# The final layer norm in tiles of 512 columns instead of 128

### What is the reference?

```python
def _layernorm(x, axis=-1, eps=1e-5):
    m = jnp.mean(x, axis=axis, keepdims=True)
    v = jnp.var(x, axis=axis, keepdims=True)
    return (x - m) / jnp.sqrt(v + eps)

x = L0_attn_x                                   # (4, 8192, 1024) float32
x = _layernorm(x + _L0_attn_ref(x, ...))        # linear attention block
x = _layernorm(x + _L0_ffn_ref(x, ...))         # 2 layers: local attention and gated MLP
return x
```

### What was edited?

The tile of the final stage is 512 columns wide instead of 128, in every buffer, operation and transfer of the stage, and there are OW // FT = 8 tiles instead of 32. The order of the operations and what they wait for stay as they were.

```diff
+        FT = 512
         with ExitStack() as es:
-            x1t = [self.sbuf(f"x1t{i}", (128, NCH, 128), BF16, es) for i in range(2)]
-            tsb = self.sbuf("fin_t", (128, NCH, 128), F32, es)
...
+            x1t = [self.sbuf(f"x1t{i}", (128, NCH, FT), BF16, es) for i in range(2)]
+            tsb = self.sbuf("fin_t", (128, NCH, FT), F32, es)
...
-            for ti in range(32):
-                col = HALO + 128 * ti
+            for ti in range(OW // FT):
+                col = HALO + FT * ti
                 sl = ti % 2
-                ld = s.dma("sync", x1t[sl][:, :, :], self.x1b[:, :, 128 * ti:128 * (ti + 1)],
+                ld = s.dma("sync", x1t[sl][:, :, :], self.x1b[:, :, FT * ti:FT * (ti + 1)],
                            dx1r[sl], deps=[t_norm[sl]] + (gate if ti < 2 else []))
...
                     mm = s.add("tensor", lambda t, c=c, st=(c == 0), sp=(c == NCH - 1): t.matmul(
-                        P[0][0:1, 0:128], sb["ones_col"][:, :], tsbb[:, c, :],
+                        P[0][0:1, 0:FT], sb["ones_col"][:, :], tsbb[:, c, :],
                         start=st, stop=sp), [tcb, t_rows] if c == 0 else [])
...
                 m1 = s.add("tensor", lambda t: t.matmul(
-                    P[2][:, 0:128], onesf[0:1, 0:128], frow[1][0:1, :],
+                    P[2][:, 0:FT], onesf[0:1, 0:128], frow[1][0:1, :],
                     start=True, stop=True), [r6, t_rep, t_of])
...
                 t_store[sl] = s.dma(
-                    "sync", self.outT.rearrange("(c p) t -> p c t", p=128)[:, :, 128 * ti:128 * (ti + 1)],
+                    "sync", self.outT.rearrange("(c p) t -> p c t", p=128)[:, :, FT * ti:FT * (ti + 1)],
                     of[sl][:, :, :], dout[sl], deps=[t_norm[sl]])
```

More of the change, by code:

```diff
@@ L1648, in build_final @@
         dx1r = [s.new_dma_sem(f"x1r{i}") for i in range(2)]
+        FT = 512
         with ExitStack() as es:
-            x1t = [self.sbuf(f"x1t{i}", (128, NCH, 128), BF16, es) for i in range(2)]
-            tsb = self.sbuf("fin_t", (128, NCH, 128), F32, es)
[L1652 to L1655, removed]
+            x1t = [self.sbuf(f"x1t{i}", (128, NCH, FT), BF16, es) for i in range(2)]
+            tsb = self.sbuf("fin_t", (128, NCH, FT), F32, es)
+            tsbb = self.sbuf("fin_tb", (128, NCH, FT), BF16, es)
+            tq = self.sbuf("fin_q", (128, NCH, FT), BF16, es)
+            of = [self.sbuf(f"fin_o{i}", (128, NCH, FT), F32, es) for i in range(2)]
+            frow = [self.sbuf(f"frow{i}", (1, FT), F32, es) for i in range(4)]
             onesf = self.sbuf("onesf_s", (1, 128), F32, es)
@@ L1665, in build_final @@
             t_rep = None
-            for ti in range(32):
-                col = HALO + 128 * ti
+            for ti in range(OW // FT):
+                col = HALO + FT * ti
                 sl = ti % 2
-                ld = s.dma("sync", x1t[sl][:, :, :], self.x1b[:, :, 128 * ti:128 * (ti + 1)],
+                ld = s.dma("sync", x1t[sl][:, :, :], self.x1b[:, :, FT * ti:FT * (ti + 1)],
                            dx1r[sl], deps=[t_norm[sl]] + (gate if ti < 2 else []))
                 ta = s.add("vector", lambda v, col=col, sl=sl: v.tensor_add(
-                    tsb[:, :, :], sb["X"][:, :, col:col + 128], x1t[sl][:, :, :]),
+                    tsb[:, :, :], sb["X"][:, :, col:col + FT], x1t[sl][:, :, :]),
                     [ld, t_sq] + (gate if ti == 0 else []))
@@ L1684, in build_final @@
                     mm = s.add("tensor", lambda t, c=c, st=(c == 0), sp=(c == NCH - 1): t.matmul(
-                        P[1][0:1, 0:128], sb["ones_col"][:, :], tq[:, c, :],
+                        P[1][0:1, 0:FT], sb["ones_col"][:, :], tq[:, c, :],
                         start=st, stop=sp), [t_sq] if c == 0 else [])
                 r1 = s.add("vector", lambda v: v.tensor_scalar(
-                    frow[0][0:1, :], P[0][0:1, 0:128], 1.0 / HID, None, ALU.mult), [mm])
+                    frow[0][0:1, :], P[0][0:1, 0:FT], 1.0 / HID, None, ALU.mult), [mm])
                 r2 = s.add("vector", lambda v: v.tensor_scalar(
-                    frow[1][0:1, :], P[1][0:1, 0:128], 1.0 / HID, None, ALU.mult), [r1])
+                    frow[1][0:1, :], P[1][0:1, 0:FT], 1.0 / HID, None, ALU.mult), [r1])
                 r3 = s.add("vector", lambda v: v.tensor_mul(
@@ L1702, in build_final @@
                 m1 = s.add("tensor", lambda t: t.matmul(
-                    P[2][:, 0:128], onesf[0:1, 0:128], frow[1][0:1, :],
+                    P[2][:, 0:FT], onesf[0:1, 0:128], frow[1][0:1, :],
                     start=True, stop=True), [r6, t_rep, t_of])
                 m2 = s.add("tensor", lambda t: t.matmul(
-                    P[3][:, 0:128], onesf[0:1, 0:128], frow[2][0:1, :],
+                    P[3][:, 0:FT], onesf[0:1, 0:128], frow[2][0:1, :],
                     start=True, stop=True), [r7])
@@ L1710, in build_final @@
                     of[sl][:, :, :], tsb[:, :, :],
-                    bass.AP(P[2], 0, [[512, 128], [0, NCH], [1, 128]]), ALU.mult),
+                    bass.AP(P[2], 0, [[512, 128], [0, NCH], [1, FT]]), ALU.mult),
                     [m1, t_store[sl]])
@@ L1715, in build_final @@
                     of[sl][:, :, :],
-                    bass.AP(P[3], 0, [[512, 128], [0, NCH], [1, 128]])), [n1, m2])
-                t_rep = m2
+                    bass.AP(P[3], 0, [[512, 128], [0, NCH], [1, FT]])), [n1, m2])
                 t_store[sl] = s.dma(
-                    "sync", self.outT.rearrange("(c p) t -> p c t", p=128)[:, :, 128 * ti:128 * (ti + 1)],
+                    "sync", self.outT.rearrange("(c p) t -> p c t", p=128)[:, :, FT * ti:FT * (ti + 1)],
                     of[sl][:, :, :], dout[sl], deps=[t_norm[sl]])
```

### What does the profiler show before the change?

One profiled execution on the slowest core, in us unless ns is written; L12 is line 12 of the kernel. 1 busy time (PEld: TensorE's weight loads), 2 busy tenths in 40 slices (PEclk: granted clock), 3 DMA queues, 4 the chain that ended last, 5 costly groups with the idle time before them and its releaser, 6 DMA issues.

```text
span 11238.2 us, 79571 instructions; the slowest of 8 cores (11134.5 to 11238.2 us)
## 1 busy us (share of the span) xinstructions
PE 6847.1 (61%) x28834; PEld 2962.9 (26%) x29322; DVE 2987.2 (27%) x4764; ACT 1633.3 (15%) x2817; POOL 159.4 (1%) x263
## 2 busy tenths in 40 slices
PE   0488655654555555557788875555555567779831
PEld 0133222221222222223233332222222223223311
DVE  0011144443333333321212212333333321221234
ACT  0001012111222222210011100222222200011100
POOL 1000000000000000000000000000000000000000
PEclk9979877776556555566789987556555566889955
DMA  9501300001000000001222222000000001223221
GB/s 118 61 1 14 40 0 7 12 8 23 2 1 1 1 2 1 0 15 23 58 72 62 58 75 69 2 1 1 2 1 1 0 19 23 64 69 77 60 60 50
DMA packets 602300, 325.73 MB, mean 29 GB/s; under 512 B 489212, under 2 KB 541036, under 8 KB 600384
## 3 DMA queue, kind: packets, MB, share of 16 engines
q0 software_dynamic: 75136, 112.27, 6.8%
q1 hardware_dynamic: 302720, 123.39, 4.3%
q10 hardware_dynamic: 224064, 84.96, 3.1%
HBM read 374.31 MB, written 59.77 MB: 39 GB/s over the span
## 4 chain that ended last, share of the span: by engine, by line
PE 51%; DVE 23%; issue 8%; DMA 7%; ACT 6%; another core or an unknown queue 4%; DVEq 1%; ACTq 0%; POOL 0%; SPq 0%; POOLq 0%
PE M0b L1562 6%; PE M1b L1562 5%; DMA w1g<-w1bf 3%; PE kps L492 3%; PE vps L503 3%; PE M0b L1622 2%; PE M1b L1622 2%; PE p2b L767 2%; DMA w2b<-w2bf 2%; PE p2b L639 1%; PE L0b L1138 1%; PE L0b L1232 1%; ACT pt L1246 1%; DMA x1t<-x1b 1%
## 5 line engine op out<-in xcount | busy, mean ns | idle before, releaser
L1562 PE MATMUL M0b<-xt,w1a 128*128 128x512 bf16 (+1 forms) x1709 | 449.4, 411 | 101.4 <-DVE xt L1521 70.6
L492 PE MATMUL kps<-WkSb,X_g 128*128 128x512 bf16 x616 | 190.1, 463 | 431.8 <-DMA WvSb<-Wv 422.4
L1562 PE MATMUL M0b<-xt,w1g 128*128 128x512 bf16 (+1 forms) x1726 | 417.5, 387 | 53.2 <-DMA w1g<-w1bf 50.1
L1622 PE MATMUL M0b<-hbuf,w2b 128*128 128x512 bf16 (+1 forms) x1728 | 393.3, 385 | 64.8 <-DMA w2b<-w2bf 39.5
L1562 PE MATMUL M1b<-xt,w1a 128*128 128x512 bf16 x1365 | 378.4, 424 | 87.1 <-DVE xt L1521 57.8
L1595 DVE SCALAR_TENSOR_TENSOR hbuf<-M0b,gout 128x512 bf16<-128x512 f32 x220 | 143.4, 652 | 1017.0 <-ACT gout L1587 1005.6
L1622 PE MATMUL M1b<-hbuf,w2b 128*128 128x512 bf16 x1380 | 333.5, 397 | 40.8 <-DMA w2b<-w2bf 21.8
L1562 PE MATMUL M1b<-xt,w1g 128*128 128x512 bf16 x1381 | 340.4, 389 | 22.8 <-DMA w1g<-w1bf 19.1
L1595 DVE SCALAR_TENSOR_TENSOR hbuf<-M1b,gout 128x512 bf16<-128x512 f32 x176 | 121.7, 692 | 834.2 <-ACT gout L1587 825.0
L1246 ACT ACTIVATE pt<-L0b,mrowH 128x512 bf16<-128x512 f32 (+1 forms) x320 | 213.1, 669 | 674.2 <-PE L0b L1243 577.8
L1246 ACT ACTIVATE pt<-L1b,mrowH 128x512 bf16<-128x512 f32 (+1 forms) x320 | 213.3, 669 | 623.3 <-PE L1b L1243 525.5
(11 more groups left out here) (372 smaller groups left out, 10984.5 us busy)
## 6 DMA issues: line engine op xcount, KB each, us to landing
w1a<-w1bf SPq DMA_DIRECT2D x198, 256.0 KB, 3.2
w1g<-w1bf ACTq DMA_DIRECT2D x198, 256.0 KB, 3.4
w2b<-w2bf SPq DMA_DIRECT2D x144, 256.0 KB, 3.0
w2b<-w2bf POOLq DMA_DIRECT2D x126, 256.0 KB, 2.9
w2b<-w2bf ACTq DMA_DIRECT2D x126, 256.0 KB, 2.7
w1bf<-w POOLq DMA_DIRECT2D x8, 2816.0 KB, 207.6
outT<-fin_o SPq DMA_DIRECT2D x32, 512.0 KB, 3.5
w2bf<-w POOLq DMA_DIRECT2D x8, 1408.0 KB, 276.8
```

The lines of the kernel that those rows point to most:

```text
L492: mm = s.add("tensor", lambda t, c=c, half=half, xs=xsl, st=(c == 0): t.matmul(kps[half][:, :], xs(c), Wk[:, c, 512 * half:512 * (half + 1 ...
L1562: mm = s.add("tensor", lambda t, banks=banks, wt=wt, half=half, fin=fin, nn=nn, st=(fin == 0): t.matmul(banks[half][:, 0:nn], wt[:, fin, : ...
L1622: mm = s.add("tensor", lambda t, c=c, j=j, sl=sl, half=half, nn=nn, st=(j == 0), sp=(j == 21): t.matmul(P[c][:, 0:nn], w2b[sl][:, 128 * c: ...
```

### What were the times without the change?

| what | value |
|---|---|
| time, median of 2 runs | 11,354.9 us (11,184.41 to 11,525.39) |
| the profiled execution's own time | 11,239.92 us |
| its span on the slowest core | 11,238.2 us |
| PE (matmul) busy | 6,847.1 us, 61% of the span |
| DVE (VectorE) busy | 2,987.2 us, 27% |
| ACT (ScalarE) busy | 1,633.3 us, 15% |
| chain that ended last | PE 51%, DVE 23%, issue 8%, DMA 7%, ACT 6% |
| start of the final stage's first matmul (L1680) | 10,736.4 us |

### Did it help?

The kernel now needs 1.9% less time.

| | before | after |
|---|---|---|
| time, median of all timed runs | 11,306.18 us (10 runs, 11,184.41 to 11,525.39) | 11,044.45 us (11 runs, 11,020.43 to 11,334.08) |
| ratio after / before | | 0.9809, 95% interval 0.976 to 0.9859 |
| final stage, core 5 | 510.0 us | 355.7 us |
| one round of the stage, store to store | 15.68 us for 128 columns | 44.05 us for 512 columns |

The rows before the prediction are of core 2 of the kernel before, whose stage is 1.5 us shorter than that of core 5.

What follows compares the result with a forecast made beforehand. The final layer norm was taken as a serial chain bound by waits between engines and for loads: 33 us plus 8.5 us per tile, eight tiles 332 us, 170 us less, about 5 given back; 11,040 us, range 10,960 to 11,180.

Steps and rivals of the forecast that it cites:

- The sum of the arithmetic: Final layer norm, one tile of 512 columns: all chain work except the load was to take 33 us.
- the column sums: Final layer norm, one wide tile: sixteen matmuls of 512 columns at 1.2 GHz, 0.43 us each, 7.1 us with hand-overs.
- Scaling VectorE's rows: Final layer norm: from 1,221 ns for 1,024 columns and about 0.15 us fixed, the multiply takes 4.4 us for 4,096.
- the reciprocal: Final layer norm, one wide tile: 3.4 us, between 941 ns for 128 and 6,542 ns for 1,024 elements.
- The last store: End of the final layer norm: the last, larger store was to give back about 5 us of the gain.
- The wait for the load: Final layer norm, each wide tile: 1 MB load waiting behind a 2 MB store, 6 to 12 us, say 8.5.
- rounds before the change: Final layer norm before the change: 32 tiles, 15.68 us from store to store, were to take about 502 us.
- The forecast rate: Loads and stores of the final layer norm: about 250 GB/s when full, from DMA engines 19% busy at 49 GB/s.
- The way to the other side: Final layer norm, eight cores' wide transfers at most 75 GB/s: 40 us wait per tile, time about 11,290 us; no separate chance.
- The clock: TensorE's granted clock in the final layer norm should stay at 0.50; if it rose, another 40 us would go.
- a base: Whole kernel before the change: forecast started from 11,184 us of the quicker timed run and 11,240 us of the profiled one.

### Why was the prediction right?

The prediction gave 11,040 us, from 165 us less in the final layer norm and nothing elsewhere; the time was 11,044.45 us. The mechanism was right; that the time itself came within 5 us is partly luck, as the last paragraph of this section shows. The main cause is the one it named: the stage is a serial chain, each round of it pays a price that does not depend on the width, and 8 rounds pay it instead of 32. From one round of 15.68 us at 128 columns and 44.05 us at 512, a column costs 0.0739 us and a round 6.22 us (an estimate that draws a straight line through two widths), and 24 rounds less at that price are 149 us of the 154.3 us that the stage lost (510.0 to 355.7 us, from the last eviction of the MLP to the end). With the transfers alone widened the stage was 448.3 us, 61.7 us of the gain (the loads were waited for 92.4 us instead of 154.3), and wider arithmetic brought the remaining 92.6 us. With the arithmetic wide and each transfer put back to four of 128 columns the stage was 369.0 us, 13.3 us more than with the whole change, so longer packets were not the main cause.

**The sum of the arithmetic was right.** It said 33 us for a wide round without the load; the trace has 32.03 us. Most of that difference is one term: the column sums, put at 7.1 us at 1.2 GHz, were waited for 6.45 us, because the clock rose within them (below). Scaling VectorE's rows with a fixed part of about 0.15 us gave 4.4 us for 4,096 columns, and the multiply took 4,421 ns; the reciprocal was put at 3.4 us between its rows for 128 and 1,024 elements, and took 3,341 ns. By 1,225 ns at 1,024 columns and 4,425 ns at 4,096 the sum X + x1 has 1.042 ns per column and 158 ns that come with each instruction. The Trainium skill, "VectorE: DVE Perf Modes", section "Side-by-side: where the cycles go for N=2048 bf16", gives about 150 cycles of start and 8 of pipe fill per instruction at 0.96 GHz, an estimate of 165 ns; the trace agrees within 7 ns. Of the 158 us that VectorE's time in the stage lost, 36 are such starts on VectorE, 59 are waits for the other engines and gaps between its own instructions (30.1 + 17.0 + 11.8; some 7 us of them are the clock), and 63 are waits for the load. The last store, four times as large, took 4 us of this back.

**The wait for the load was mis-sized.** The prediction took 8.5 us, the middle of its own 6 to 12 us; it was 12.0 us. The eight waits came to 91.1 us where 8.5 us each makes 68, so 23 us less were won. The arithmetic (8 us), the last store (3.7 us given back instead of 5) and rounds before the change that were a little longer than forecast (505.7 us of VectorE's time instead of 502) returned most of it, and the stage lost 154 us instead of 165. The forecast rate of about 250 GB/s was near: 3 MB of store and load take 12.6 us at it (an estimate), and from the store's issue to the load's landing it was 0.4 + 11.4 = 11.8 us in the median. What failed is that 8.5 us in effect let the load and the store overlap, and they did not. Landing times of the loads after the change, core 5:

```profile
DMA to landing us min/median/max: 6.0/11.4/11.5
```

The 6.0 us are those of the first load of the stage, with no store ahead of it; the others were issued 0.4 us behind a store of 2 MB that itself landed after 7.8 us in the median. Whether it is the order in the queue or the sharing of the transfer engines that makes such a load late is not shown: no run put load and store into different queues. With each load issued two tiles ahead, as soon as its buffer was free, the wait was gone but for the first one, and the stage was 264.7 us.

**The way to the other side did not come.** The wide transfers of eight cores were feared to move at 75 GB/s, a wait of 40 us, and it was 12 us. The stores show what the transfers move. Landing times in us of the stores of before and then of after, core 5:

```profile
DMA to landing us min/median/max: 3.2/3.5/3.8
```

```profile
DMA to landing us min/median/max: 6.9/7.8/7.8
```

The least of them, 3.2 us for 512 KB and 6.9 us for 2 MB, make about 425 GB/s with 2.0 us that do not depend on the size (an estimate); over the eight cores the medians for 2 MB are 7.8 to 8.8 us. The Trainium skill, "DMA: Bandwidth & Descriptors", section "Anatomy of one DMA — SWDGE (gpsimd) path", has a fixed cost of about 2.0 us and 436 GB/s for transfers that GpSimd issues, which gives 3.2 and 6.8 us for these sizes (an estimate); the least times of SyncE's queue here agree with it, and the medians lie above. So the 75 GB/s read off earlier stages was no limit of the transfers.

**The clock nearly stayed.** It was said to stay at 0.50, the 1.2 GHz level. In the stage after, the mean granted clock was 0.53 in 10,800 to 10,900 us: in the round shown the first eight column sums took 3.57 us at a granted clock of 0.50, the second eight 2.83 us, with 0.90 over their last 1.26 us, so that most of that stretch ran at the 2.4 GHz level. Over the eight rounds that is 28.5 us for the first eight and 21.3 us for the second, some 7 us in all, of the 40 us that the prediction set for a clock that rose.

**What the whole-kernel ratio says beyond this.** A ratio of 0.9809 puts the time before at about 11,260 us (11,044.45 / 0.9809) and the gain at about 215 us, of which the stage explains 154; its interval, 0.976 to 0.9859, begins at about 158 us and has 0.98 inside, so whether the gain is above 2% is open. The prediction started from some 11,205 us and forecast 165 us less: a base about 55 us too low and a gain about 50 us too small nearly cancelled. The lowest times differ by 164 us (11,184.41 and 11,020.43). On cores 4 to 7 of the profiled executions the last eviction of the MLP starts at 10,624.5 to 10,659.8 us before and at 10,629.2 to 10,655.5 us after, so no second gain was found ahead of the stage. That the rest of the ratio is scatter between executions of the same kernel is likely and not shown.

### What carries over to other kernels?

A serial chain of small tiles is priced by the profiles of one round at two widths: split it into a part per column and a part per round, and count the rounds. A wider tile pays the second part fewer times on every engine at once; but the wait for a load that is issued only behind the store of the tile before grows with the tile (4.76 us at 128 columns, 12.02 us at 512). Issuing each load two tiles ahead, as soon as its buffer is free, brought as much here at 128 columns (510.0 to 357.4 us) as four times the width (355.7 us), and both together gave 264.7 us. When a transfer's rate is estimated, the bandwidth that an earlier stage used is a lower bound only.

### What was not expected of the hardware?

The clock rose within the bursts of the wide rounds, among the second eight column-sum matmuls of 512 columns (2.83 us against 3.57 us for the first eight in one round); with 128 columns the granted clock was 0.50 in every stretch of the stage that was read on core 5, from 10,635 to 11,130 us.

With the arithmetic at 512 columns and the transfers at 128, four loads of 256 KB issued one after the other occupied SyncE's queue for 6.19 us, where a single one took 0.59 us: issue itself grew to 1.6 us per transfer (median 1,628 ns). The four stores ahead of them, 3.95 us, show it too (0.38 us for one alone). What the issue waits for is not shown.
